# Feed-forward written out unit by unit in another order, and softplus in four parts from PSUM

### What is the reference?

```python
def _L0_attn_ref(x, norm_w, in_proj_w, conv_w, conv_b, x_proj_w, dt_w, dt_b, A_log, D_param, out_proj_w):
    xn = x * jax.lax.rsqrt(jnp.mean(x * x, axis=-1, keepdims=True) + EPS) * norm_w
    x_inner, z = jnp.split(jnp.einsum('bld,ed->ble', xn, in_proj_w), 2, axis=-1)
    ...
    x_ssm = jnp.einsum('bld,ed->ble', xc, x_proj_w)
    dt = jax.nn.softplus(x_ssm[..., -1:] * dt_w[:, 0] + dt_b)
    ...
        h = dA * h + (dt_t * u_t)[..., None] * B_t[:, None, :]   # dA = exp(dt * A), 16 states
        y_t = jnp.sum(h * C_t[:, None, :], axis=-1) + D_param * u_t
    ...
    return jnp.einsum('ble,de->bld', y * _silu(z), out_proj_w) + residual

def _L0_ffn_ref(x, w1, g1, w2, g2, w3, g3):
    def _linear_bit(x, w, g):
        xq = _act_quant(_rmsnorm(x, g))      # round(x * 127 / max|x|), per token
        return jnp.einsum('bsd,od->bso', xq, _ternary_quant(w))
    h = jax.nn.silu(_linear_bit(x, w1, g1)) * _linear_bit(x, w2, g2)   # 2048 wide
    return _linear_bit(h, w3, g3)
```

### Which lines change?

In the feed-forward, all loops become sixteen units written out on each engine. `hg`, `kk`, `k3` and the output row get two buffers, chosen by the unit's parity. VectorE makes the input scales and factors two units ahead at the unit's end, and takes slice 1 ahead of the output of unit u-2. TensorE holds parts 2 and 3 of the contraction of u-2 until after slice 2 of u, ahead of slice 3, and the PSUM banks of the transposes are dealt anew. In the scan stage, Relu goes into PSUM (`psO`, the last quarter into `psP`) in four quarters, and VectorE adds each quarter to `log1p` into `dtT`; the waits go by quarters.

```diff
-DSLOT = [[22, 23, 24, 25], [27, 28, 30, 31]]
-SSLOT = [27, SLOTS + 1]
+DSLOT = [[22, 23, 24], [28, 29, 30]]
+MSLOT = [21, 26, 29, 31]
+SSLOT = [26, 28, SLOTS, SLOTS + 1]
...
+        def rectified(g, j):
+            if j == NP - 1 and not (type(g) is int and g == 0):
+                return psP[:]
+            return psO[:].rearrange("p (n t) -> p n t", n=PAIR)
...
-            def softplus(g, half):
-                r = HALF[half]
-                dve.wait_ge(soft_made, 2 * g + half + 1)
-                dve.tensor_tensor(dtT[:, r, :], dtT[:, r, :], log1p, ALU.add).then_inc(dt_made, 1)
+            def softplus(g, j):
+                m = PAIR * j % EARLY
+                dve.wait_ge(soft_made, NP * g + j + 1)
+                dve.tensor_tensor(dtT[:, PAIR * j:PAIR * j + PAIR, :], log1p[:, m:m + PAIR, :], rectified(g, j),
+                                  ALU.add).then_inc(dt_made, 1)
...
-                if s in (0, 4 * EARLY):
-                    act.wait_ge(dt_made, 2 * g + 1 + s // (4 * EARLY))
+                if s % (4 * PAIR) == 0:
+                    act.wait_ge(dt_made, NP * g + s // (4 * PAIR) + 1)
...
-                if part == 3:
-                    for k in range(EC)[h]:
-                        ins = act.activation(dtT[:, k, :], dtrow, ACT.Relu, bias=dt_b[:, k:k + 1], scale=dt_w[:, k:k + 1])
+            def rectify(g, j):
+                if j == 0:
+                    act.wait_ge(dtrow_in, 16 * g + 16)
+                    act.wait_ge(xss_made, g + 1)
+                elif j < NP - 1 or (type(g) is int and g == 0):
+                    act.wait_ge(dt_made, NP * g + j)
...
+                else:
+                    act.wait_ge(zs_made, NP * (g + 1))
+                for n in range(PAIR):
+                    k = PAIR * j + n
+                    ins = act.activation(rectified(g, j)[:, n, :], dtrow, ACT.Relu, bias=dt_b[:, k:k + 1], scale=dt_w[:, k:k + 1])
+                if j % 2:
                     ins.then_inc(soft_made, 1)
...
-HBANK = [2, 0, 1, 2]
-ABANK = [0, 1]
+HBANK = [0, 1, 1, 2]
+ABANK = [2, 0]
...
-        kk = sb("kk", [P, 2])
+        kk = sb("kk", [P, 2, 2])
-        hg, qh = sb("hg", [P, F]), sb("qh", [P, F])
+        hg, qh = sb("hg", [P, 2, F]), sb("qh", [P, F])
-        row = sb("out_row", [P, D])
+        row = sb("out_row", [P, 2, D])
...
+            for u in range(U):
+                if u:
+                    root(u - 1)
+                gain_hidden(u, 0)
+                if u + 2 < U:
+                    gained(u + 2)
+                for s in range(1, HC):
+                    gain_hidden(u, s)
...
+            for u in range(2):
+                prepare(u)
+                scale_inputs(u)
+                factors(u)
+            for u in range(U):
+                hidden_slice(u, 0)
+                if u:
+                    sum_squares(u - 1)
+                    hidden_max(u - 1, 1)
+                    scale_hidden(u - 1)
+                hidden_slice(u, 1)
+                if u > 1:
+                    output(u - 2)
+                hidden_slice(u, 2)
+                hidden_max(u, 0)
+                if u + 2 < U:
+                    prepare(u + 2)
+                hidden_slice(u, 3)
+                if u + 2 < U:
+                    scale_inputs(u + 2)
+                    factors(u + 2)
...
+            for u in range(U):
+                gates(u, 1)
+                if u + 1 < U:
+                    inputs_out(u + 1)
+                if u + 2 < U:
+                    normalise(u + 2)
+                gates(u, 2)
+                if u:
+                    hidden_out(u - 1)
+                gates(u, 3)
+                if u:
+                    hidden_turned(u - 1, 0)
+                    hidden_turned(u - 1, 1)
+                if u + 1 < U:
+                    inputs_turned(u + 1)
+                squares(u, 0)
+                if u:
+                    hidden_turned(u - 1, 2)
+                if u + 1 < U:
+                    gates(u + 1, 0)
+                if u:
+                    hidden_turned(u - 1, 3)
+                squares(u, 1)
...
+            for u in range(U):
+                expand(u, 1)
+                expand(u, 2)
+                if u > 1:
+                    contract(u - 2, 2)
+                    contract(u - 2, 3)
+                expand(u, 3)
+                if u:
+                    turn_hidden(u - 1, 0)
+                    turn_hidden(u - 1, 1)
+                if u + 1 < U:
+                    turn_inputs(u + 1)
+                if u:
+                    contract(u - 1, 0)
+                    turn_hidden(u - 1, 2)
+                    contract(u - 1, 1)
+                if u + 1 < U:
+                    expand(u + 1, 0)
+                if u:
+                    turn_hidden(u - 1, 3)
...
```

More of the change, by code:

```diff
@@ L720 @@
 RSLOT = [8, 13]
-DSLOT = [[22, 23, 24, 25], [27, 28, 30, 31]]
-SSLOT = [27, SLOTS + 1]
+DSLOT = [[22, 23, 24], [28, 29, 30]]
+DSLOT_FIRST = [SLOTS + 2, SLOTS + 3, SLOTS + 4]
+MSLOT = [21, 26, 29, 31]
+MSLOT_FIRST = [SLOTS + 3, SLOTS + 6]
+SSLOT = [26, 28, SLOTS, SLOTS + 1]
+SSLOT_FIRST = [SLOTS + 6, SLOTS + 8]
 LEAD = 2
@@ L1061, in prepare @@
                     finish_z(g, ZSLOT.index(s - 2), p, first)
[L1062 to L1065, removed]
+                when = SSLOT[0:2] + SSLOT_FIRST if first0 else SSLOT
+                if s in when:
+                    softplus(g, when.index(s))
             def complete(g, s, p):
@@ L1095, in _ @@
             softplus(0, 0)
+            softplus(0, 1)
             finish_z(0, NP - 1, 0, True)
@@ L1179, in soften @@
                     if half:
-                        act.wait_ge(dt_made, 2 * g + 1)
+                        act.wait_ge(dt_made, NP * g + 2)
                     for k in range(EC)[h]:
@@ L1186, in soften @@
                 if part == 2:
-                    act.activation(log1p, log1p, ACT.Ln, bias=1.0)
-                if part == 3:
-                    for k in range(EC)[h]:
-                        ins = act.activation(dtT[:, k, :], dtrow, ACT.Relu, bias=dt_b[:, k:k + 1], scale=dt_w[:, k:k + 1])
+                    act.activation(log1p, log1p, ACT.Ln, bias=1.0).then_inc(soft_made, 1)
+            def rectify(g, j):
[4 more added lines that the diff above has]
+                    act.wait_ge(dt_made, NP * g + j)
+                    if j == 2 and type(g) is int and g == 0:
+                        act.wait_ge(xnT_made, 4)
+                else:
[4 more added lines that the diff above has]
+                if j % 2:
                     ins.then_inc(soft_made, 1)
@@ L1210, in prepare @@
                     tanh_z(g, ZSLOT.index(s), first)
+                when = MSLOT[0:2] + MSLOT_FIRST if first else MSLOT
+                if s in when:
+                    rectify(g, when.index(s))
                 for half in range(2):
-                    if s - (first and half and OFFSET) in DSLOT[half]:
-                        soften(g, half, DSLOT[half].index(s - (first and half and OFFSET)))
+                    when = DSLOT_FIRST if first and half else DSLOT[half]
+                    if s in when:
+                        soften(g, half, when.index(s))
             def group(g, p, after=True):
@@ L1243, in _ @@
             soften(0, 0, 0)
+            rectify(0, 0)
             soften(0, 0, 1)
@@ L1246, in _ @@
             soften(0, 0, 2)
-            soften(0, 0, 3)
+            rectify(0, 1)
             tanh_z(0, 3, True)
@@ L1314, in prepare @@
                     elif not first:
-                        pe.wait_ge(xss_made, g)
+                        pe.wait_ge(dt_made, 2 if type(g) is int and g == 1 else NP * g - 1)
                     for m in range(DC):
@@ L1324, in prepare @@
                             pe.wait_ge(zs_made, NP * g)
+                        if not (type(g) is int and g < 2):
+                            pe.wait_ge(dt_made, NP * g)
                     elif not first:
@@ L1333, in prepare @@
                         pe.wait_ge(out_read, 2 * (g - 1))
+                    elif part == 0 and not first:
+                        pe.wait_ge(dt_made, NP)
                     for k in range(6 * part, 6 + 2 * part):
@@ L1545, in _ @@
             out = io["out"].rearrange("(u p) d -> u p d", p=P)
-            with sp.Fori(0, U) as u:
+            for u in range(U):
                 sp.wait_ge(row_made, u + 1)
-                sp.dma_start(out[bass.ds(u, 1)].rearrange("a p d -> (a p) d"), row[:]).then_inc(stored, 16)
-            sp.wait_ge(stored, 16 * U)
+                sp.dma_start(out[u], row[:, u % 2, :]).then_inc(stored[u % 2], 16)
+            for p in range(2):
+                sp.wait_ge(stored[p], 8 * U)
         @block.gpsimd
@@ L1553, in _, with gained, gain_hidden, root @@
             pool.wait_ge(g_in, 48)
-            def gained(u, first=False):
+            def gained(u):
                 pool.wait_ge(yr_made, u + 1)
-                if not first:
+                if u:
                     pool.wait_ge(aint_made, 2 * u)
```

(198 more changed lines are left out.)

28 lines of the change are left out of this document (11 added, 17 removed).

### What does the profiler show before the change?

The page is one execution under the profiler, slowest core; times in us unless marked ns, Lnnn a source line. Parts: engine busy times, 40 slices in busy tenths (PEclk is TensorE's granted clock), DMA queues, the critical chain, the costliest instruction groups (busy, mean ns, idle before and its releaser), DMA issues. The chain is left out here.

```text
span 2177.2 us, 28186 instructions
## 1 busy us (share of the span) xinstructions
PE 1840.7 (85%) x8877; PEld 1426.5 (66%) x8910; DVE 1609.9 (74%) x2028; ACT 1221.2 (56%) x2569; POOL 1150.1 (53%) x601
## 2 busy tenths in 40 slices
PE   5898999998999976788989898988989886288787
PEld 4787888887888854576767667766767664144443
DVE  5555445455545455999999999999999996777775
ACT  2333333333333346685776858585776853777775
POOL 3222112122111024888897979888897993244442
PEclk9899999999999988999999999999999998599998
DMA  7010000010000012020110202020010401300000
GB/s 265 2 38 20 19 19 19 19 39 19 19 19 19 8 70 81 0 81 1 42 39 12 71 1 80 1 68 14 24 58 4 155 0 55 129 10 14 19 14 20
DMA packets 27423, 86.59 MB, mean 40 GB/s; under 512 B 4408, under 2 KB 5696, under 8 KB 23616
## 3 DMA queue, kind: packets, MB, share of 16 engines
q1 hardware_dynamic: 27328, 85.45, 10.9%
HBM read 80.98 MB, written 4.46 MB: 39 GB/s over the span
## 5 line engine op out<-in xcount | busy, mean ns | idle before, releaser
L938 POOL TENSOR_TENSOR hs<-duT,bc 128x1024 f32<-128x1024 f32 x256 | 598.2, 2364 | 28.5 <-PE psY L1276 26.7
L1276 PE MATMUL psY<-hs,half_ident 128*128 128x256 f32 x2048 | 502.1, 398 | 109.7 <-DVE hs L1035 109.7
L1276 PEld LDWEIGHTS psY<-hs,half_ident 128*128 128x128 f32 x2048 | 403.3, 199 | 196.5 <-DVE hs L1035 129.2
L1128 ACT ACTIVATE psA<-dtT,decay 128x252 f32<-128x252 f32 x1024 | 423.5, 459 | 0.2
L1027 DVE TENSOR_TENSOR_SCAN psA<-psA,hs 128x1024 f32<-128x1024 f32 x160 | 365.9, 2287 | 14.2 <-ACT psA L1128 8.4
L355 DVE TENSOR_REDUCE nmax<-psS 128x2 f32<-128x512 f32 x128 | 88.3, 691 | 276.7 <-PE psS L604 276.2
L472 ACT ACTIVATE prob<-psS,nmax 128x256 f32<-128x256 f32 x256 | 107.2, 470 | 311.8 <-DVE nmax L355 311.7
L955 POOL TENSOR_TENSOR hs<-hs,bc 128x1024 f32<-128x1024 f32 x96 | 233.5, 2432 | 74.7 <-DVE hs L1027 74.7
L242 POOL COPY qblk<-qT 32x512 f32<-32x512 f32 x64 | 38.8, 606 | 397.6 <-DVE qT L348 395.6
L1027 DVE TENSOR_TENSOR_SCAN hs<-psA,hs 128x1024 f32<-128x1024 f32 x96 | 218.8, 2279 | 0.0
L1298 PE MATMUL psP<-xnT,winT 128*128 128x256 f32 x928 | 213.8, 384 | 5.1 <-DVE uT L1014 2.7
(11 more groups left out here) (230 smaller groups left out, 3233.4 us busy)
## 6 DMA issues: line engine op xcount, KB each, us to landing
bc<-ssm_rows SPq DMA_DIRECT2D x64, 512.0 KB, 4.2
ctx_raw<-in_ctxT SPq DMA_DIRECT2D x16, 1024.0 KB, 4.8
w_raw<-in_w SPq DMA_DIRECT2D x2, 4096.0 KB, 18.2
xres<-in_x SPq DMA_DIRECT2D x4, 1024.0 KB, 15.0
winT<-in_win SPq DMA_DIRECT2D x1, 4096.0 KB, 12.4
winT<-in_w SPq DMA_DIRECT2D x1, 4096.0 KB, 15.5
out_x<-out_row SPq DMA_DIRECT2D x16, 256.0 KB, 2.0
wkv_raw<-in_wkvT SPq DMA_DIRECT2D x2, 1024.0 KB, 10.6
```

Of the source, the lines that this page charges most:

```text
L938: pool.tensor_tensor(hs[:, s % RING], duT[:, s // 4, :].unsqueeze(1).to_broadcast([P, NQ, TG]), bc[:, 0, q * NQ:(q + 1) * NQ, :], ALU.mult ...
L1128: ins = act.activation(psA[:, s % 2, n, :, 1:L], d, ACT.Exp, scale=decay[:, k, m:m + 1])
L1276: ins = pe.matmul(psY[:, k % 2, 0:TG], half[:], hs[:, s % RING, n, :], start=False, stop=(SUMMED.index(s) % 4 == 3 and n == NQ - 1))
```

### What were the times without the change?

| | before |
|---|---|
| median of 3 runs | 2179.44 us (2176.01 to 2179.88) |
| profiled execution, its own time | 2179.02 us |
| its span in the profile | 2177.2 us |
| mean granted TensorE clock | 0.940 |
| busy: TensorE / VectorE / ScalarE / GpSimd | 85% / 74% / 56% / 53% |
| scan slots, first to last decay (844 to 1816 us) | about 976 us |
| output rows of the feed-forward, first to last | 1926.5 to 2173.9 us |

### What did the forecast say?

It took a ring of waits to bound the feed-forward, with TensorE's 14.75 us below the new period, and VectorE the scan stage. 2179 less 31 (feed-forward) less 8 (scan) gave 2140 us, range 2122 to 2162.

### Did it help?

New time over old: 0.9781, so faster.

The kernel after takes 2132.67 us (median of 4 runs, 2131.91 to 2133.38), the one before 2179.66 us beside it (median of 4): a ratio of 0.9781, 95% interval 0.9769 to 0.9794, so 47 us faster. The profiled execution of after took 2133.0 us, its span is 2131.2 us at a mean granted clock of 0.939.

What follows compares the result with a forecast made beforehand.

Steps and rivals of the forecast that it cites:

- a ring of waits through VectorE's output row and scales: Feed-forward: contraction, output row, scales, hidden slice and TensorE's next gate matmul form waits that set the 17.88 us period.
- 31 us forecast for the feed-forward: Feed-forward: breaking the waits saves 2.4 us in about 13 units, so 31 us.
- 8 us for the scan stage: Scan stage: shorter softplus additions take 15 us off VectorE, new waits return about half, 8 us remain.
- two buffers: Feed-forward: four tiles get two buffers as part of breaking the waits; no separate size given.
- the new period, put at 15.5 us from 17.88: Steady feed-forward unit: period falls to about 15.5 us, a little above TensorE's 14.75, 2.4 us less.
- TensorE's 14.75 us busy time in one unit: Steady feed-forward unit of 17.88 us: TensorE busy 14.75 us; the new period was put a little above this.
- the tail: End of the feed-forward: prologue and tail keep their serial chain; no saving was counted.
- VectorE, busy 929 of 976 us in the scan stage, sets its length: Scan stage: VectorE is busy 929 of 976 us, so its durations count there.
- new waits would give back about half: Scan stage: ScalarE and VectorE alternating on one PSUM bank return about half of 15 us, leaving 8 us.
- 15 had been reckoned: Scan stage: with one operand in PSUM, softplus additions save 15 times 0.98 us, 15 us, on VectorE.

### Why the time fell by 47 us, and where the prediction's two sums were off

The prediction was 2140 us and the time 2132.67, inside its range of 2122 to 2162. It is right in direction and in the mechanism of its main term, a ring of waits through VectorE's output row and scales. Of its two terms one was sized too small (31 us forecast for the feed-forward, 46 measured) and the other too large (8 us for the scan stage, nothing in the profiles of the kernels before and after, about 3 us over the profiles of all runs). The two errors partly cancel, so that the sum came so near is in part luck.

**The cause.** The feed-forward became faster because VectorE, whose instructions run in the order written, no longer stands in front of a hidden slice waiting for TensorE's contraction of an earlier unit and then working through that unit's output and the next one's scales. Before, in a unit at full clock, VectorE waited 1.03 us for the contraction, then made the output row (0.75 us), four small scale operations and a 0.69 us maximum, and began the slice 3.4 us after it had become idle; TensorE's next gate matmul waited 2.41 us for that slice. Now the slice comes first, TensorE waits 0.58 us, and a unit at full clock takes 13.92 us instead of 16.82. With the row and the scales moved back ahead of the slice, all else new, units at full clock took 18.4 us and the kernel 2195.6 us: the whole gain was gone, and more. With only the row moved back they took 15.63 us, and the kernel 2170.96 us. Writing the loops out without changing the order gave a ratio of 1.0017 (0.9997 to 1.0037), and putting TensorE's contraction parts back into their old places left units at 13.92 us; so neither loop cost nor TensorE's order is the cause. The Trainium skill (Perfetto Trace Analysis, Tensor Engine Instruction) says that VectorE, ScalarE and GpSimd work strictly first in, first out; this case's trace agrees, since the next slice's inputs were ready by 2011.58 us, while VectorE stood idle for the contraction until 2012.70 us and began the slice at 2015.05 us.

How the gain divides between the row and the scales is not shown. Both moved-back kernels have TensorE's new order, in which no matmul of a hidden slice is left behind the contraction to fill the wait; the row ahead of the slice with TensorE's old order was not run.

**The second buffer of hg.** The prediction named two buffers as part of the change without a price. With a single buffer for hg, the hidden row times its gain, and the new order, units took 15.02 us against 13.92: 12 or 13 units, some 13 us. VectorE's maximum then waited 2.4 us in each for GpSimd, which may not write the next unit's row while the last one is still to be quantised. The second buffers of the other three tiles were not tried by themselves.

**Step that was mis-sized: the new period, put at 15.5 us from 17.88.** It is 13.92 us. The prediction took TensorE's 14.75 us busy time in one unit as a floor. That unit was one of four of twelve at a granted clock of 0.90; a unit at 1.00 took 16.81 us with TensorE busy 13.54 us, and after the change TensorE is busy 13.24 us in 13.93. So both the starting period and the floor were read from an untypical unit. The sum by rows: twelve steady units less 2.9 us each (16.82 to 13.92) are 35 us; four units of before that had been 1.0 us longer at lower clock are 4 us; the last three rows, which came 41.5 us after the thirteenth and now 34.0, are 7.5 us. Together 46 us instead of the 31 forecast.

**Step that the prediction left out: the tail.** It said that the tail keeps its serial chain. The last row came 15.25 us behind the one before it, and after the change 9.84 us. Most of this is not the order: with the loops written out and the old order kept the last row came 11.26 us behind, at a granted clock of 1.00, where the kernel before had 0.63 and TensorE was busy 10.12 us instead of 6.12 with the same 32 matmuls. So some 4 of the 46 us are a stretch of low clock in the one profile of before.

**Step that was sized too large: 8 us from the softplus additions.** The prediction argued that VectorE, busy 929 of 976 us in the scan stage, sets its length, and that new waits would give back about half of what shorter additions save. The additions did become shorter, by 12 to 13 us where 15 had been reckoned. But VectorE's waits for decays from ScalarE grew from 8.4 to 19.4 us (19.7 to 20.3 us in four other kernels with the new stage), so 11 us came back and not half. The scan's last read-out starts at 1819.4 us in both kernels, before and after; over all profiles, three with the old stage and five with the new one, the stage is about 3 us shorter, all of it in the first group. The kernel with the new feed-forward and the old scan stage had a median of 2140.2 us, which would allow the 8 us, but its times spread over 15 us; so a gain of that size is unlikely by the traces and not excluded by the times.

In the slots where the additions stand, ScalarE has, besides the decays, an Exp and an Ln of softplus with two table loads of 1.28 us around the Ln. With Exp and Ln left out, and the loads with them, the scan stage shrank by 24 to 25 us at unchanged VectorE work, and the waits for decays fell to 1.2 us. So in these slots ScalarE holds VectorE up, although it is busy only 69% of the stage and VectorE 94%. That run took 65 us of work off ScalarE; it does not say that one microsecond less on ScalarE is worth more than one on VectorE. The Trainium skill (ScalarE: Activation LUTs, What ACT_TABLE_LOAD costs) puts one load at 1283 ns; the trace agrees, 15 loads of 1283 ns ahead of the Ln and as many ahead of the next decay.

**Why the additions became shorter.** Two operands in SBUF took 1.22 to 3.09 us for 1024 elements, with one operand in PSUM each 512 took 0.66 to 0.69 us. The Trainium skill (SBUF — State Buffer, SBUF: two separate sides) says that a VectorE instruction with two SBUF inputs and a GpSimd instruction lock each other out of a shared pair of ports. The trace fits it: the one addition that took 1.22 us ran at 842.4 us, before GpSimd's first product at 843.7 us. No run here took GpSimd's work away to show it.

What stays open: between the profiles of before and after the new scan stage was 4 us ahead in its first group (first residual at 1002.4 against 1006.5 us) and lost this again in the last ones, where the granted clock is 0.93 to 0.94 against 0.96 to 0.97 before. Stretches at 0.93 to 0.94 stand in other groups in the other profiles, with the old scan stage too, so nothing ties this loss to the change; what brings such a stretch on was not tried.

### What carries over to other kernels?

In a pipeline of units an instruction that waits for another engine's late result belongs behind the work whose inputs are ready, and a tile that two units then use at once may need a second copy; one row of 0.75 us put ahead of a ready slice cost 38 us here, with the other engine's order as it was. Move one engine's order with the others' in view: what an early instruction costs depends on what the engine that waits for it still has to do. Read a period and a floor from several units, and look at the granted clock of each, before using one as typical. A high busy share of a stage does not say that the engine sets its pace in the slots that a change touches: look which waits end last in just those slots.

### What was unexpected of the hardware?

A wait of TensorE could cost twice. With the output row moved back, TensorE stood 2.28 to 2.30 us in every unit. Two of thirteen units kept a granted clock of 1.00 and took 15.62 and 15.63 us, 1.7 us more than the new kernel's; in the other eleven the clock fell just behind the wait, to a mean of 0.90 over the unit, and they took 17.1 to 17.3 us, another 1.5 us. Of the 39 us by which its thirteen units grew, 13 times 1.7 us came at full clock and 11 times 1.5 us with the lower one. In the new kernel, where that wait is 0.58 us, the granted clock over the steady units is 1.00. The length of the wait alone does not decide it: with the scales moved back too TensorE stood 3.76 us or more in every unit, and three of thirteen kept a clock of 1.00. Why a given unit falls and another does not, no run here shows.
